# Expert layer rebuilt: gating in four chunks, turned gate weights inside the groups, attention's statistics and loads moved ahead

## The chip, the cores and the metric

The kernel runs on one core of one Trainium2 chip. The metric is the device time of one execution in microseconds (us), as the median of several runs. The core has a matrix engine (PE, with its weight loads PEld), a vector engine (DVE), a scalar engine (ACT), a general engine (POOL) and a queue for transfers (SP). Each engine works through its own list of instructions in order; they wait for each other by semaphores only. The matrix engine's output goes to PSUM, eight banks of 512 f32 values on each of 128 partitions; all other tiles lie in SBUF.

## The reference

The input x is 16 sequences of 256 tokens with 128 channels, all f32. Four layers are each added to x: a selective scan, a layer of experts, a full attention, and six local attention layers with their own feed-forward parts. What the change touches is the second, and the beginning of the third:

```
xn     = layernorm(x)                          # mean and variance of each token over 128 channels
probs  = softmax(xn @ gate_w.T)                # 8 experts for each of 4096 tokens
top two experts of each token; an expert whose count exceeds cap = 1.25 * 4096 / 8 is dropped for all
h      = silu(xn @ w1[e].T + b1[e])
y      = h @ w2[e].T + b2[e]
x      = x + sum over the token's two experts of weight * y
x      = x + attention(layernorm(x))           # 16 heads of 8 channels, with a table of relative biases
```

## The kernel before, in words

X holds all tokens in SBUF for the whole kernel: 32 tiles (TILES) of 128 tokens by 128 channels; a sequence is two tiles (TPS). The layers follow one another as blocks: each block begins when all engines have left the block before, and its semaphores are cleared at the end with another barrier (`Semaphores.clear`, L40 to L42).

`layernorm_stats` (from L96) is a block of its own, called by the expert layer (as e), by attention (as a) and before the local layers (as n). DVE makes bn_stats of 32 tiles (L115), joins the two halves that bn_stats gives in seven small operations (L120 to L129), and POOL raises the variance to the power -0.5 (L140). It ends with the same barrier.

`expert_layer` (L659) then loads W1, W2, B1, B2 and the gate weights Wg, in this order (L718), and works in three stages.

*Gating*, a sequence at a time: DVE normalises its two tiles (L749), PE turns them (`transpose_x`, L852), ACT copies the turned tiles to `xw` (L823), PE makes 8 logits a token from `xw` and Wg (L861), DVE copies these to L (L756), and POOL copies `xw` to XT (L730), where all turned tokens are kept for the experts. PE waits for all five loads before its first transpose. The loop over sequences is a hardware loop (Fori) of pairs.

*Selection*, once, over all 32 tiles (L766 to L789): softmax over the 8 logits with the exponential on ACT (L827); every expert compared with every other, 8 x 8 values a token (L775 to L781), so that `rank` counts the experts above it; counts over tokens on DVE and over partitions by a product with ones on PE (L868); the weights L times the chosen ones and those kept. POOL, ACT and PE wait for it.

*Experts*, in 8 groups of four tiles (TG), each with 8 experts; n = 8r + e counts them. PE's `first` (L875) multiplies 512 tokens by W1 of the expert, ACT's Silu (L835) makes h from it, PE's `second` (L884) multiplies h by W2, and DVE adds it to X times the token's weight in four operations (L804). ps_h, h and ps_y have two buffers each. The order on PE in a group is written out by hand:

```
first(r, 0)
for e in range(E):
    if e + 1 < E:
        first(r, e + 1)
    second(r, e)
```

Then the group's weights, copied by POOL to `gw` (L737), are turned by PE (L898), copied by ACT to gT (L838) and multiplied by B2 (L904), and DVE adds this bias to X (L809).

`full_attention` (L914) calls `layernorm_stats`, then starts its block. SP loads four weights, three small tables (bq, bk, far), two rows (bv, bo) and `near`, 1 MB (L977 to L985). DVE waits for all ten before it places Wq and Wk (L1104). POOL first sets memory: three `ks` tiles (L1013), five `Va` tiles (L1016), and a column of each (L1019). Then POOL's `parts(b)` splits the projections of sequence b into three bf16 terms (L1026 to L1032), SP copies these into stacked tiles (`stack`, L995 to L1004), and PE's first score (L1280) needs the whole stack of sequence 0. DVE's `values(0)` (L1057) waits for all of POOL's memsets, and DVE makes three bf16 terms of `near` beside this (L1110 to L1123).

## Time and profile before

| what | us |
|---|---|
| median of three runs (4611.27 to 4621.48) | 4617.66 |
| the profiled execution, its own time | 4610.12 |
| its span, first to last instruction | 4607.5 |
| PE busy in the span | 4151.5 (90%) |
| DVE busy | 3684.9 (80%) |
| ACT busy | 3309.1 (72%) |
| POOL busy | 2551.7 (55%) |

The profile is that of one execution. The span is 2.6 us shorter than the device time of the same execution. Busy shares are over the whole span, of which the local layers take most; the stages named above lie between 585 and 868 us. PEclk, or granted clock, is the share of TensorE's 2.4 GHz that the chip granted in a stretch: 0.50 is 1.2 GHz. Matrix products of f32 values are issued as two passes, transposes as one, so one product counts as two instructions in a row. In a timeline a row with xN joins N instructions of a kind that follow each other; its duration is from the first start to the last end, so it can overlap the next row a little. What stands in brackets is the engine's idle time before the row, and what ended it.

### The profile page before, as it was taken

Reading aid. Unit: us, or ns where it says so; the run is one execution under the profiler, and the core shown is the slowest. Engines: PE = TensorE matmul, PEld = TensorE weight load, DVE = VectorE, ACT = ScalarE, POOL = GpSimd, SP = SyncE. Lnnn points to the kernel's source line nnn. Section 1 sums busy time; section 2 is a strip of 40 time slices with the busy share of each in tenths; the row PEclk is TensorE's granted clock in tenths of the full one; section 3 lists DMA queues with packets and bytes.
Section 4 is the critical chain, followed back from the end, with each engine's and each line's share of the span. In section 5 each row is a group of like instructions: output and inputs, shape, how many; then the busy total and the mean of one; then the engine's idle time right before and its main releaser. Section 6 shows DMA issues by size and latency. Waiting matters only on the chain. (4 is left out here: it accounts for less than half of the span.)

```text
span 4607.5 us, 147709 instructions
## 1 busy us (share of the span) xinstructions
PE 4151.5 (90%) x58824; PEld 3055.8 (66%) x58824; DVE 3684.9 (80%) x7093; ACT 3309.1 (72%) x6161; POOL 2551.7 (55%) x3050
## 2 busy tenths in 40 slices
PE   6888849499589999999999999999999999899996
PEld 4666636377447776777767777677767777677775
DVE  4999945466478888888878888788878888788884
ACT  5777713266367877888878888788878888788885
POOL 1777710311066665666656666566656666566662
PEclk8999969799799999999999999999999999999998
DMA  1000000233121111111112111121111211111111
GB/s 28 15 15 15 11 10 0 51 59 60 49 47 44 42 34 49 49 34 42 34 47 51 34 42 35 46 52 34 42 47 34 51 34 41 48 34 41 35 37 55
DMA packets 188686, 176.08 MB, mean 38 GB/s; under 512 B 130927, under 2 KB 171128, under 8 KB 177144
## 3 DMA queue, kind: packets, MB, share of 16 engines
q1 hardware_dynamic: 184952, 166.45, 15.1%
q8 instruction: 465, 7.62, 0.7%
q14 instruction: 197, 1.61, 0.1%
q10 hardware_dynamic: 3072, 0.40, 0.1%
HBM read 23.82 MB, written 4.20 MB: 6 GB/s over the span
## 5 line engine op out<-in xcount | busy, mean ns | idle before, releaser
L2228 POOL TENSOR_TENSOR l_qk<-l_qk,l_t 128x512 f32<-128x512 f32 x768 | 972.6, 1272 | 565.9 <-DVE l_t L2045 565.6
L1687 PE MATMUL l_ps_w<-l_Wqkv,l_sT 128*128 128x512 f32 x2304 | 1159.2, 612 | 25.9 <-DMA l_Wqkv<-in_w_qkv_dram 12.0
L2257 POOL TENSOR_TENSOR l_qk<-l_qk,l_rn 128x512 f32<-128x512 f32 x768 | 798.1, 1050 | 21.5
L1873 ACT ACTIVATE l_sq<-l_ps_w 128x512 f32<-128x512 f32 x768 | 460.3, 599 | 226.3 <-PE l_ps_w L1687 220.8
L1687 PEld LDWEIGHTS l_ps_w<-l_Wqkv,l_sT 128*128 128x128 f32 x2304 | 395.5, 192 | 255.9 <-issue 190.0
L2030 DVE TENSOR_REDUCE l_n<-l_sq 128x8 f32<-128x512 f32 x768 | 509.5, 674 | 67.4 <-ACT l_sq L1873 51.3
L1697 PE MATMUL l_ps_t<-ident,l_qk 128*128 128x128 f32 x3072 | 472.3, 276 | 10.3 <-POOL l_qk L2257 4.1
L1697 PEld LDWEIGHTS l_ps_t<-ident,l_qk 128*128 128x128 f32 x3072 | 355.4, 141 | 99.4 <-issue 76.0
L1749 PE MATMUL l_ps_o<-l_PTz,l_Vs 128*64 128x64 f32 x6144 | 404.9, 230 | 8.9 <-issue 7.5
L1749 PEld LDWEIGHTS l_ps_o<-l_PTz,l_Vs 128*64 128x64 f32 x6144 | 314.9, 138 | 124.6 <-ACT l_PTz L1914 78.4
L1749 PE MATMUL l_ps_o<-l_PTz,l_V 128*64 128x64 f32 x6144 | 386.9, 223 | 10.9 <-issue 10.7
L1764 PEld LDWEIGHTS l_ps_o<-l_Wo,l_oT 128*128 128x128 f32 x3072 | 358.0, 192 | 45.6 <-issue 45.6
L642 POOL TENSOR_TENSOR m_dBu<-m_Bs,m_du 128x512 f32<-128x512 f32 x256 | 324.9, 1276 | 99.7 <-ACT m_Bs L535 97.1
L1764 PE MATMUL l_ps_o<-l_Wo,l_oT 128*128 128x128 f32 x3072 | 358.7, 275 | 0.1
L1895 ACT COPY l_kT<-l_ps_t 128x512 f32<-128x512 f32 x384 | 224.1, 584 | 173.3 <-PE l_ps_t L1697 165.4
L1893 ACT COPY l_qT<-l_ps_t 128x512 f32<-128x512 f32 x384 | 224.7, 585 | 150.7 <-PE l_ps_t L1697 138.2
L1749 PEld LDWEIGHTS l_ps_o<-l_PTz,l_V 128*64 128x64 f32 x6144 | 317.5, 139 | 11.9 <-issue 11.9
L2069 DVE TENSOR_REDUCE l_den<-l_ps_s 128x8 f32<-128x512 f32 x384 | 263.6, 687 | 71.3 <-ACT l_ps_s L1902 64.3
L2043 DVE TENSOR_TENSOR l_qk<-l_ps_w,l_ownq 128x512 f32<-128x512 f32 x384 | 263.5, 686 | 70.3 <-ACT l_sq L1873 68.0
L1720 PE MATMUL l_ps_s<-l_kT,l_qT 64*32 64x64 f32 x24576 | 289.7, 225 | 31.9 <-issue 31.7
L577 DVE TENSOR_TENSOR_SCAN m_hs<-m_ps_dA,m_dBu 128x512 f32<-128x512 f32 x256 | 310.4, 1213 | 5.8 <-ACT m_ps_dA L543 5.7
L1720 PEld LDWEIGHTS l_ps_s<-l_kT,l_qT 64*32 64x32 f32 x24576 | 281.5, 105 | 47.7 <-issue 37.4
(284 smaller groups left out, 9508.3 us busy)
## 6 DMA issues: line engine op xcount, KB each, us to landing
l_Vs<-l_V SPq DMA_DIRECT2D x96, 768.0 KB, 5.4
l_Vs<-l_V SPq DMA_DIRECT2D x96, 128.0 KB, 5.3
l_Wqkv<-in_w_qkv_dram SPq DMA_DIRECT2D x12, 768.0 KB, 4.7
m_stack<-m_T SPq DMA_DIRECT2D x192, 32.0 KB, 1.9
a_qs<-a_qs SPq DMA_DIRECT2D x96, 64.0 KB
a_ks<-a_ks SPq DMA_DIRECT2D x32, 192.0 KB
l_xs<-X SPq DMA_DIRECT2D x96, 64.0 KB
l_xf<-X SPq DMA_DIRECT2D x96, 64.0 KB
```

Of the source, the lines that this page charges most:

```text
L577: nc.vector.tensor_tensor_scan(hs[k % 4][:, :, :].rearrange("p j l -> p (j l)"), ps_dA[k % 2][:, :], dBu[k % RING][:, :, :].rearrange("p j ...
L642: nc.gpsimd.tensor_tensor(dBu[k % RING][:, :, :], Bs[k % RING][:, :, :], du[g][:, :].unsqueeze(1).to_broadcast([P, NS, SEQ]), ALU.mult).th ...
L1687: nc.tensor.matmul(ps_w[j % 2][:, :], sT[:, t * P:t * P + P], Wqkv[:, c * CH:c * CH + CH], start=True, stop=True).then_inc(qkv_made, 1)
L1697: ins = nc.tensor.transpose(ps_t[:, x * P:x * P + P], qk[:, 4 * t + c, x * P:x * P + P], ident[:, :])
L1720: ins = nc.tensor.matmul(ps_s[hf][WIN * c:WIN * c + WIN, c0:c0 + 2 * WIN], qT[s][r:r + D, 4 * G + j, w * WIN:w * WIN + WIN], kT[s][r:r + D ...
L1749: ins = nc.tensor.matmul(ps_o[D * y:D * y + D, c0:c0 + P].rearrange("p (e o q) -> p e o q", e=2, o=2)[:, :, odd, :], (V if odd else Vs)[s] ...
L1764: ins = nc.tensor.matmul(ps_o[:, t * P:t * P + P], oT[:, j, t * P:t * P + P], Wo[:, half_l, j, :].rearrange("p a n -> p (a n)"), start=(j ...
L1873: nc.scalar.activation(sq[c % 2][:, :], ps_w[j % 2][:, :], ACT.Square).then_inc(sq_done, 1)
L2030: nc.vector.tensor_reduce(n2[:, t, HC * c:HC * c + HC], sq[c % 2][:, :].rearrange("p (h e) -> p h e", h=HC), AX_X, ALU.add).then_inc(n2_ma ...
L2069: nc.vector.tensor_reduce(den[g % 2][:, :], ps_s[g % 2][:, :].rearrange("p (h k) -> p h k", h=8), AX_X, ALU.add).then_inc(summed, 1)
L2228: nc.gpsimd.tensor_tensor(qk[:, 4 * t + c, :], qk[:, 4 * t + c, :], t2[c % 2][:, :], ALU.add).then_inc(roped, 1)
L2257: nc.gpsimd.tensor_tensor(v, v, rn[:, t, HC * c:HC * c + HC].unsqueeze(2).to_broadcast([P, HC, D]), ALU.mult).then_inc(scaled, 1)
```

## The change

The statistics of the expert layer move into its block. DVE makes them in four chunks of 8 tiles (bn_stats, bn_aggr, plus EPS), and POOL raises each chunk to -0.5. The gate weights are loaded first, and the ten loads of attention are requested behind the expert weights, into tiles that live from here to the end of the kernel (`AttentionInputs`). The normalised tiles are made on POOL, with four buffers; ACT copies the turned tiles straight to XT; the logits of a chunk stay in a PSUM bank of their own, from which the selection reads. The selection is made for each chunk of four sequences, after DVE has made the statistics of all chunks. PE makes `first` of experts 0 and 1 before it sums the counts of the four chunks.

In the groups PE's order becomes second(n), first(n + 2) through all 64, without a break between groups; the gate weights are turned behind expert 2 and the bias products made behind expert 5, and gw and gT have two buffers. ACT's copy stands behind expert 3. DVE makes bn_stats of the group before behind expert 2 of each group, and bn_aggr and the addition behind expert 3; the last group's come at the end. POOL raises these to -0.5, four tiles at a time, for attention, whose own statistics block goes. All hardware loops of the expert layer are written out. The copy of the logits, the copy `xw` and its copy on POOL go.

```diff
-def expert_layer(nc, X, ident, gate_w, w1, b1, w2, b2):
+def expert_layer(nc, X, ident, gate_w, w1, b1, w2, b2, following):
...
-        mean, rstd = sb("mean", [P, TILES]), sb("rstd", [P, TILES])
-        layernorm_stats(nc, X, mean, rstd, "e")
+        stats, mv = sb("stats", [P, TILES, 6]), sb("mv", [P, TILES, 2])
+        var, rstd, root = sb("var", [P, TILES]), sb("rstd", [P, TILES]), sb("root", [P, CT])
...
             @block.sync
             def _(sp):
+                sp.dma_start(Wg[:, :], gate_w).then_inc(gate_in, 16)
                 for dst, src in ((W1[:, :, :], w1.rearrange("e h f -> h e f")), (W2[:, :, :], w2.rearrange("e f g -> f e g")),
-                                 (B1[:, :], b1), (B2[:, :], b2), (Wg[:, :], gate_w)):
+                                 (B1[:, :], b1), (B2[:, :], b2)):
                     sp.dma_start(dst, src).then_inc(loaded, 16)
+                following.request(sp)
 
             @block.gpsimd
             def _(pool):
+                def inverse(c):
+                    at = slice(c * CT, c * CT + CT)
+                    pool.wait_ge(var_ready, c + 1)
+                    nc.gpsimd.tensor_tensor(rstd[:, at], var[:, at], root[:, :], ALU.pow).then_inc(rstd_ready, 1)
+
+                def norm(b):
+                    pool.wait_ge(rstd_ready, b // CS + 1)
+                    need(pool, turned, b - XN + 1)
+                    for t in range(TPS):
+                        at = b * TPS + t
+                        ins = nc.gpsimd.tensor_scalar(xn[b % XN][:, t, :], X[:, at, :], mv[:, at, 0:1], rstd[:, at:at + 1],
+                                                      ALU.subtract, ALU.mult)
+                    ins.then_inc(normed, 1)
+
+                nc.gpsimd.memset(root[:, :], -0.5).then_inc(roots_set, 1)
+                pool.wait_ge(roots_set, 1)
...
-                for e in range(1, E):
...
+                    norm(CS * c)
+                    if c + 1 < CHUNKS:
+                        inverse(c + 1)
+                    if c == 0:
+                        for e in range(1, E):
+                            nc.gpsimd.memset(earlier[:, e, 0:e], 1.0).then_inc(consts, 1)
+                    for b in range(CS * c + 1, CS * c + CS):
+                        norm(b)
                 pool.wait_ge(weighted, 1)
 
...
+                def weights(r):
+                    need(pool, gt_made, r - 1)
+                    nc.gpsimd.tensor_copy(gw[r % 2][:, :, :], L[:, r * TG:r * TG + TG, :]).then_inc(gw_ready, 1)
+
+                def next_inverse(r):
+                    at = slice(r * TG, r * TG + TG)
+                    pool.wait_ge(next_var, r + 1)
+                    nc.gpsimd.tensor_tensor(following.rstd[:, at], var[:, at], root[:, 0:TG], ALU.pow).then_inc(next_rstd, 1)
+
+                weights(0)
+                for r in range(GROUPS):
+                    if r + 1 < GROUPS:
+                        weights(r + 1)
+                    if r:
+                        next_inverse(r - 1)
+                next_inverse(GROUPS - 1)
+                pool.wait_ge(next_rstd, GROUPS)
...
+                def moments(c):
+                    for t in range(c * CT, c * CT + CT):
+                        nc.vector.bn_stats(stats[:, t, :], X[:, t, :]).then_inc(bn_done, 1)
+                    for t in range(c * CT, c * CT + CT):
+                        dve.wait_ge(bn_done, t + 1)
+                        nc.vector.bn_aggr(mv[:, t, :], stats[:, t, :]).then_inc(aggr_done, 1)
+                    dve.wait_ge(aggr_done, c * CT + CT)
+                    at = slice(c * CT, c * CT + CT)
+                    nc.vector.tensor_scalar(var[:, at], mv[:, at, 1], EPS, None, ALU.add).then_inc(var_ready, 1)
+
+                k = Chain(dve, pick)
+
...
+                for c in range(CHUNKS):
+                    dve.wait_ge(logits_made, CS * c + CS)
+                    choose(c)
...
+                def next_moments(r):
+                    dve.wait_ge(bias_added, r + 1)
+                    for t in range(r * TG, r * TG + TG):
+                        nc.vector.bn_stats(stats[:, t, :], X[:, t, :]).then_inc(next_bn, 1)
+
+                def next_spread(r):
+                    dve.wait_ge(next_bn, r * TG + TG)
+                    for t in range(r * TG, r * TG + TG):
+                        nc.vector.bn_aggr(following.mv[:, t, :], stats[:, t, :]).then_inc(next_aggr, 1)
+                    dve.wait_ge(next_aggr, r * TG + TG)
+                    at = slice(r * TG, r * TG + TG)
+                    nc.vector.tensor_scalar(var[:, at], following.mv[:, at, 1], EPS, None, ALU.add).then_inc(next_var, 1)
+
+                for r in range(GROUPS):
+                    for e in range(E):
+                        update(r, e)
+                        if r and e == 2:
+                            next_moments(r - 1)
+                        if r and e == 3:
+                            next_spread(r - 1)
+                    add_bias(r)
+                next_moments(GROUPS - 1)
+                next_spread(GROUPS - 1)
 
...
+                def expo(c):
+                    act.wait_ge(lowered, c + 1)
+                    at = slice(c * CT, c * CT + CT)
+                    nc.scalar.activation(L[:, at, :], L[:, at, :], ACT.Exp).then_inc(exp_done, 1)
+
+                for b in range(SEQS):
+                    keep_turned(b)
+                    if b % CS == 2 and b > CS:
+                        expo(b // CS - 1)
+                expo(CHUNKS - 1)
+                act.wait_ge(loaded, 16 * 4)
+
...
+                def keep_weights(r):
+                    act.wait_ge(gt_made, r + 1)
+                    need(act, bias_made, r - 1)
...
-                experts(0)
-                with act.Fori(1, GROUPS) as r:
-                    experts(r)
+                        hidden(r, e)
+                        if e == 3:
+                            keep_weights(r)
...
+                def logits(b):
+                    pe.wait_ge(xt_ready, b + 1)
...
+                        c0 = (b % CS * TPS + t) * E
+                        ins = nc.tensor.matmul(ps_chunk[b // CS][:, c0:c0 + E], XT[:, b, t * P:t * P + P], Wg[:, :], start=True, stop=True)
...
-                transpose_x(0, 0)
...
+                def turn_weights(r):
                     pe.wait_ge(gw_ready, r + 1)
...
-                experts(0)
-                with pe.Fori(1, GROUPS) as r:
-                    experts(r)
+                pe.wait_ge(loaded, 16 * 4)
+                first(0, 0)
+                first(0, 1)
+                pe.wait_ge(counted, CHUNKS)
+                for c in range(CHUNKS):
+                    ins = nc.tensor.matmul(ps_c[:, 0:E], ones[:, :], counts[:, c, :], start=(c == 0), stop=(c == CHUNKS - 1))
+                ins.then_inc(summed, 1)
+                for n in range(GROUPS * E):
+                    r, e = divmod(n, E)
+                    second(r, e)
+                    if n + 2 < GROUPS * E:
+                        first(*divmod(n + 2, E))
+                    if e == 2:
+                        turn_weights(r)
+                    if e == 5:
+                        bias(r)
         sem.clear()
...
+class AttentionInputs:
...
+    def request(self, sp):
+        for dst, src in self.parts + self.rest:
+            sp.dma_start(dst, src).then_inc(self.loaded, 16)
+        with self.nc.allow_non_contiguous_dma(reason="small"):
+            for dst, src in self.small:
+                sp.dma_start(dst, src).then_inc(self.loaded, 16)
+
+
+def full_attention(nc, X, ident, inputs):
...
-        mean, rstd = sb("mean", [P, TILES]), sb("rstd", [P, TILES])
-        layernorm_stats(nc, X, mean, rstd, "a")
...
-                for i, w in enumerate((w_q, w_k, w_v, w_o)):
-                    sp.dma_start(W[:, i, :], w).then_inc(loaded, 16)
...
-                sp.dma_start(near[:, :, :], bass.AP(tensor=table.tensor, offset=0, ap=[[1, P], [SPAN, H], [1, P]])
-                             ).then_inc(loaded, 16)
                 sp.wait_ge(ones_set, STACKS)
...
+        expert_layer(nc, X, ident, a["gate_w"], a["e_w1"], a["e_b1"], a["e_w2"], a["e_b2"], inputs)
+        full_attention(nc, X, ident, inputs)
```

`choose(c)` holds the same operations as the selection before, each on 8 tiles; `update`, `add_bias`, `first`, `second` and `hidden` are those of before with constant places. `next_inverse` and `inverse` use the same power operation. Attention's block keeps all else.

## Rows read from the trace of the kernel before

**Rows 1.** Busy time by stage (columns: PE, PEld, DVE, ACT, POOL, PEclk, DMA).

```profile
585.27:610.21 24.94, 0.00 (x0) 0.00 (x0) 9.81 (x44) 0.00 (x0) 6.15 (x11) 0.51 0.16 44
610.21:649.96 39.75, 21.90 (x96) 20.05 (x96) 11.14 (x44) 5.96 (x16) 6.40 (x16) 0.50 0.00 0
649.96:666.60 16.64, 0.59 (x2) 0.50 (x2) 15.23 (x15) 0.42 (x1) 0.03 (x1) 0.50 0.00 0
666.60:805.90 139.30, 132.15 (x736) 92.51 (x736) 77.67 (x264) 49.74 (x73) 1.65 (x8) 0.98 0.00 0
805.90:839.21 33.31, 0.00 (x0) 0.00 (x0) 8.67 (x39) 0.00 (x0) 20.86 (x15) 0.52 0.20 44
839.21:868.11 28.90, 5.52 (x20) 4.05 (x20) 14.21 (x18) 2.42 (x6) 12.77 (x8) 0.62 0.27 46
```

**Rows 2.** Timeline, 575 to 650 us: starts of steps.

```profile
586.87 1.95 DVE L115 BATCH_NORM_STATS2 stats_e<-X  x8 [1.60 <-PEq L42]
...
596.58 5.43 POOL L140 TENSOR_TENSOR e_rstd<-var_e,half_e 128x32 f32<-128x32 f32 x1 [9.92 <-DVE var_e L129]
...
610.21 0.69 PE L852 MATMUL e_ps_x<-ident,e_xn 128*128 128x128 f32 x2 [25.40 <-DMA e_Wg<-in_gate_w_dram]
```

**Rows 3.** Timeline of DVE in the scan's preparation and in a local layer.

```profile
20.99 1.64 DVE L237 BATCH_NORM_STATS2 m_stats<-X 128x6 f32<-128x128 f32 x8
...
1357.68 0.25 DVE L2104 BATCH_NORM_AGGREGATE l_mv<-l_stats 128x2 f32<-128x6 f32 x2
```

**Rows 4.** Groups by line and shape, POOL (columns: busy us, mean ns, idle before).

```profile
L2234 POOL TENSOR_SCALAR l_n<-l_n 128x32 f32<-128x32 f32 x192 | 61.5, 320 | 162.9 <-DVE l_n L2030 155.0
...
L634 POOL TENSOR_TENSOR m_du<-m_DELTA,m_UC 128x256 f32<-128x256 f32 x32 | 25.1, 785 | 3.0 <-DVE m_DELTA L605 3.0
...
L229 POOL TENSOR_TENSOR m_rstd<-m_var,m_half 128x8 f32<-128x8 f32 x4 | 6.6, 1654 | 22.0 <-DVE m_var L249 22.0
```

**Rows 5.** Timeline of the selection, 650 to 666 us.

```profile
650.42 0.42 DVE L767 TENSOR_TENSOR e_L<-e_L,e_top 128x256 f32<-128x256 f32 x1
...
654.90 2.29 DVE L776 TENSOR_TENSOR e_level<-e_L 128x2048 f32<-128x2048 f32 x1
...
665.18 0.59 PE L868 MATMUL e_ps_c<-e_counts,e_ones 128*128 128x8 f32 x2 [15.46 <-DVE e_counts L783]
```

**Rows 6.** Timeline, POOL's cast beside a cast of DVE.

```profile
851.79 1.66 DVE L1121 CAST a_nearb<-a_near 128x2048 bf16<-128x2048 f32 x1
852.31 1.61 POOL L1026 CAST a_QK<-a_QKf 128x512 bf16<-128x512 f32 x1
```

**Rows 7.** Timeline of the expert groups; the last row is six groups on.

```profile
670.82 1.24 PE L884 MATMUL e_ps_y<-e_W,e_h 128*128 128x128 f32 x8 [0.41 <-ACT e_h L835]
...
679.76 1.05 PE L884 MATMUL e_ps_y<-e_W,e_h 128*128 128x128 f32 x8
...
680.86 1.13 DVE L804 SCALAR_TENSOR_TENSOR X<-e_ps_y,e_L,X 128x128 f32<-128x128 f32 x4 [0.63 <-PE e_ps_y L884]
...
681.52 2.10 PE L884 MATMUL e_ps_y<-e_W,e_h 128*128 128x128 f32 x16
...
685.80 1.98 PE L875 MATMUL e_ps_h<-e_XT,e_W 128*128 x4
...
787.98 1.99 PE L875 MATMUL e_ps_h<-e_XT,e_W 128*128 x4
```

**Rows 8.** Timeline from the end of attention's statistics to its first score.

```profile
823.29 10.40 POOL L1013 MEMSET a_ks<- 11x4096 bf16 x3 [0.89 <-POOLq L42]
...
838.33 0.38 POOL L1019 MEMSET a_Va<- 128x32 f32 x5
839.21 0.39 DVE L1104 COPY a_Wp<-a_W 128x256 f32<-128x256 f32 x1 [22.39 <-DMA a_near<-in_table_dram]
...
845.76 0.61 POOL L1026 CAST a_QK<-a_QKf 128x512 bf16<-128x512 f32 x1 [7.05 <-ACT a_QKf L1165]
...
868.14 0.37 PE L1280 MATMUL a_ps_s<-a_ks,a_qs 72*128 72x256 bf16 x1 [19.85 <-DMA a_ks<-a_ks]
```

More of the change, by code:

```diff
@@ L724, in _ @@
                 pool.wait_ge(consts, 2)
-                for e in range(1, E):
-                    nc.gpsimd.memset(earlier[:, e, 0:e], 1.0).then_inc(consts, 1)
-                def turn(b, s, last):
-                    pool.wait_ge(xw_ready, b + 1)
-                    nc.gpsimd.tensor_copy(XT[:, bass.ds(b, 1), :].rearrange("p a l -> p (a l)"), xw[s][:, :]).then_inc(xt_ready, 1)
-                sequences(pool, turn)
-                pool.wait_ge(weighted, 1)
-                def group(r):
-                    need(pool, gt_made, r)
-                    nc.gpsimd.tensor_copy(gw[:, :, :], L[:, bass.ds(r * TG, TG), :]).then_inc(gw_ready, 1)
@@ L739, in _ @@
-                group(0)
-                with pool.Fori(1, GROUPS) as r:
-                    group(r)
+                for c in range(CHUNKS):
[7 more added lines that the diff above has]
+                        norm(b)
@@ L752, in turn @@
-                def turn(b, s, last):
-                    if not last:
-                        norm(b + 1, 1 - s)
-                    dve.wait_ge(logits_made, b + 1)
-                    nc.vector.tensor_copy(L[:, bass.ds(b * TPS, TPS), :],
-                                          ps_l[:, 0:TPS * E].rearrange("p (t e) -> p t e", t=TPS)).then_inc(logits_ready, 1)
-                norm(0, 0)
-                sequences(dve, turn)
-                dve.wait_ge(logits_ready, SEQS)
-                dve.wait_ge(consts, 2 + E - 1)
@@ L817, in _, with keep_turned @@
+                for r in range(GROUPS):
[8 more added lines that the diff above has]
+                next_spread(GROUPS - 1)
             @block.scalar
             def _(act):
-                def turn(b, s, last):
+                def keep_turned(b):
@@ new lines, in _, with hidden @@
+                expo(CHUNKS - 1)
+                act.wait_ge(loaded, 16 * 4)
+                def hidden(r, e):
+                    n = E * r + e
+                    act.wait_ge(h_made, n + 1)
+                    need(act, y_made, n - 1)
+                    nc.scalar.activation(h[e % 2][:, :], ps_h[e % 2][:, :], ACT.Silu, bias=B1[:, e:e + 1]).then_inc(h_ready, 1)
+                def keep_weights(r):
+                    act.wait_ge(gt_made, r + 1)
+                    need(act, bias_made, r - 1)
+                    nc.scalar.copy(gT[r % 2][:, :], ps_x[0:E, :]).then_inc(gt_ready, 1)
@@ L851, in transpose_x @@
                     for t in range(TPS):
[L852 removed]
+                        ins = nc.tensor.transpose(ps_xn[b % 2][:, t * P:t * P + P], xn[b % XN][:, t, :], ident[:, :])
                     ins.then_inc(turned, 1)
[L855 to L859 removed]
+                def logits(b):
+                    pe.wait_ge(xt_ready, b + 1)
@@ L866, in _ @@
-                sequences(pe, turn)
-                pe.wait_ge(counted, 1)
-                nc.tensor.matmul(ps_c[:, 0:E], ones[:, :], counts[:, :], start=True, stop=True).then_inc(summed, 1)
-                pe.wait_ge(xt_ready, SEQS)
-                pe.wait_ge(weighted, 1)
+                pe.wait_ge(gate_in, 16)
+                transpose_x(0)
+                for b in range(SEQS):
+                    if b + 1 < SEQS:
+                        transpose_x(b + 1)
+                    logits(b)
@@ L886, in second @@
                     ins.then_inc(y_made, 1)
-                def experts(r):
-                    first(r, 0)
-                    for e in range(E):
-                        if e + 1 < E:
-                            first(r, e + 1)
-                        second(r, e)
+                def turn_weights(r):
                     pe.wait_ge(gw_ready, r + 1)
```

200 lines of the change are left out of this document (87 added, 113 removed).

## The prediction

> **What bounds the kernel now.** I read the stages first [rows 1]. They take 282.8 us of a span of 4607.5; everything the change touches lies between the last update of the scan (585.27) and attention's first score (868.14), and the other stages keep their code. In these rows the reader is to see which engine is full. Only the expert groups have one: PE busy 132.15 of 139.30 us. In the gating PE is busy 21.90 of 39.75 at half clock, in the selection DVE works alone (15.23 of 16.64), and in two stretches of 24.9 and 33.3 us PE does nothing. So most of this part is a chain of steps, and what is worth something is laying one over another.
>
> Next come the starts of steps [rows 2]. DVE takes the statistics from 586.87 (1.6 us of barrier behind the scan), POOL's power follows at 596.58 for 5.43 us, and PE's first transpose starts at 610.21, with the gate weights' load, the last of five, named as what it waited for. The statistics before attention are the same 16 us again.
>
> **Gating, statistics.** Removed: one pass over 32 tiles, the power of 128x32, a barrier, and the wait for the loads. Added, per chunk of 8 tiles: 8 bn_stats, in 1.64 us [rows 3]; 8 bn_aggr, two of which take 0.25, so 1.0; waits and the addition, 0.3. That is 2.95 us a chunk, and DVE makes all four before it selects: variances at 589.8, 592.8, 595.7 and 598.7. The power of 128x8 takes 1.65 [rows 4]. The gate load is now first in SP's queue. The ten loads for attention stand behind the expert weights; nothing queued on SP waits behind them inside the expert layer, whose 150 us cover them, so I cost them at nothing. Without that cover they cost what they do now, 16 us from 823.29 to 839.21 [rows 8].
>
> **Gating, norms on POOL.** 32 tensor_scalar of 128x128 move from DVE to POOL; the copies of XT leave POOL, since ACT writes XT directly, and the copies of the logits leave DVE. The trace has no such POOL operation. From below, a POOL tensor_scalar of 128x32 takes 0.32 us; from above, a two-input product of 128x256 takes 0.785 [rows 4]. I take 0.40, near the lower row, as it has one input. A chunk on POOL is then 8 x 0.40 + 1.65 = 4.85 us, and the norms would be done near 609. PE needs 21.90/16 = 1.37 us a sequence at half clock [rows 1], 5.5 a chunk, so logits would be complete near 612 to 613.
>
> **Selection.** 256 elements wide an operation takes 0.42 us, 2048 wide 2.29 [rows 5]: 0.16 + 1.04 ns an element. In a chunk, the narrow ones (64) cost 0.23 and the wide ones (512) 0.69, plus 0.03 for the wait on each result. Eight narrow ones at 0.2 to 0.26, five wide at 0.6 to 0.72 and the turn through ACT for the exponential (0.4) make 5.8 us, four times 23.2, against 16.6 before. More work, since fixed costs are paid four times, but three chunks run beside PE. DVE is free at 598.7, so it ends at 621.9 if fed; with 1 us for collisions with POOL, 622.9.
>
> Collisions: POOL's cast of 128x512 takes 0.61 us alone [rows 8], but 1.61 beside a cast of DVE [rows 6]. Norms beside DVE's selection may stretch likewise. The Trainium skill, GPSIMD Engine Reference, Specifications, says that GpSimd shares its SBUF interfaces with VectorE, with contention where VectorE has two SBUF inputs or runs in a two-port mode. By that rule the selection's two-input comparisons hit every norm made after 599; the rows show such a slowing, but not for a norm. It is the first rival.
>
> The counting product took 0.59 for its two passes [rows 5]; four of them have eight, so about 2.1. The first `second` starts at 625.0. It started at 670.82 before [rows 7], since the first two `first` products and Silu's table load came after the weights; now they lie under the last chunk. **Saved: 45.8 us.**
>
> **Expert stream.** From `second` to `second` takes 1.76 us (679.76 to 681.52), PE without a gap [rows 7]. The row at 681.52 has 16 passes, two `second`s, in 2.10, against 1.05 for one; by the starts a `second` has 0.90 of the period and a `first` 0.86. A group takes (787.98 - 685.80)/6 = 17.03 us, so 3 us beyond 8 x 1.75: transposes, a turn through ACT, bias products, and a `first` pair whose Silu nobody covers. Now transposes and bias stand between products that are ready: 0.43 + 0.90 = 1.33 more a group. PE's work after 625.0 is 64 x 0.90 + 62 x 0.86 + 8 x 1.33 = 121.5; with `second` at 0.89 when it is not first in a run, 120.8. I add 2 for the start at half clock (granted 0.50, 1.2 of 2.4 GHz, in the two stages before [rows 1]; the idle between logits and counts should leave it there): 122.8.
>
> I cost the statistics for attention inside the groups at nothing: DVE updates in 1.13 of each 1.76 us and waits 0.63 [rows 7]. 4 bn_stats (0.85) after expert 2 and 4 bn_aggr with an addition (0.9) after expert 3 delay it; `second` n+2 needs update n only some 2.6 us after `second` n ended, 1.4 more than an update needs. Without that cover they would cost 1.7 a group. ACT's copy of the weights stands behind hidden 3, and hidden 4 is ready some 0.2 us before PE asks: narrow, see the second rival. The POOL power of four tiles has nobody behind it but the last.
>
> **Tail and barrier.** After PE: the update 1.25, bias 0.8, four bn_stats 0.95, aggregation and addition 0.9, power about 1.1 (bounded by 1.65 for 128x8), barrier 0.9: 5.9 us to attention's start. Stream and tail make 128.7; before, from 670.82 to attention's start at 823.29 [rows 8], 152.5. **Saved: 23.8** (some 11.5 in the stream, 12.3 behind it, the second pass of statistics).
>
> **Attention's start.** Here the gain is less than the wait shows. DVE waited until 839.21, with the table's load named; with the load early it starts at once. But POOL's memsets run from 823.29 to 838.71, 15.42 us [rows 8], and are unchanged: `parts` stands behind them on POOL and `values` waits for them, so they are late next. `parts(0)` began 22.47 us after the stage's start, now 15.42. From there the first score came 22.38 later and should again; the near table has four operations 2048 wide behind the memsets on DVE, at 2.3 us [rows 5], and is ready earlier. Start to score: 37.8 against 44.85. **Saved: 7.0.** DVE now works beside the memsets. From below this costs 0; from above, 3.8 us of DVE work at the cast's ratio of 2.6 costs 2.3. I take 0, as most of a memset lies beside nothing. On the other side, fewer casts beside `parts(0)` may give up to 3 back.
>
> **Sum.** 45.8 + 23.8 + 7.0 = 76.6 us. Against the profiled execution (4610.12, span 4607.5) that makes 4533.5. It lies 7.5 below the median of the three runs shown, 4617.66, so against that I forecast 4541.
>
> **Rivals.**
> - *POOL bounds the gating.* At 0.785 a norm and stretched beside DVE a chunk takes POOL about 11 us instead of 4.85; norms end near 631, counts near 638, 15 us later: 4556. For it: the cast row [rows 6]. Against: DVE waits for the norms, so POOL runs alone in just those times. What the Trainium skill says (GPSIMD Engine Reference, Key points: the shared interfaces) would add to this rival, and to no term of the sum.
> - *The groups stay at 17 us*, because hidden 4 or a delayed update holds PE once in each: 8 x 1.69 = 13.5 us: 4554.
> - *The early loads do nothing*, because memsets and `parts` stretch to fill the old time: 7 us: 4548.
> - *Slower.* The place is the norm on POOL. The power of 128x32 takes 5.43 us and of 128x8 1.65, 0.16 us an element; if a tensor_scalar with two per-partition operands ran like that, 128 elements would take 20 us, 32 of them 640, and the kernel some 5180 us. From 3.0 us a norm on (32 x 3.0 + 6.6 of powers + 7.8 behind them, from 589.8, is about 77 later than 622.9) the change is no gain. Against: the 0.32 us of the 128x32 tensor_scalar [rows 4].
>
> **How the numbers follow.** Forecast 0.66, POOL-bound gating 0.15, long groups 0.12, early loads without effect 0.04, slow norm 0.03, a third of it about at the break-even. A measurement of this kernel tells 0.2%, 9 us, from no change. Faster 0.97, same 0.01, slower 0.02. Low end: no loss to the clock (2), an easier `parts(0)` (3), collisions below 1, and 6 for the spread of runs, then a few for terms overstated: 4526. High end: the first rival and 6 of spread, 4562.
>
> **What would show it.** Right: counts near 623; variances 3 us apart; DVE without idle from 587 to 623; groups at 15.3 us with no PE gap at their borders; attention's start near 754 and the first score some 38 us later, with POOL's memsets before `parts`. The forecast is wrong if a POOL norm takes over 0.7 us in the mean, if a PE gap recurs in each group, or if the unchanged stages behind the first score move by more than 2 us.

## The result, and the profile after

The changed kernel takes 4563.43 us (median of 4 runs, 4562.05 to 4571.63), beside 4619.57 of the kernel before on the same chip: ratio 0.9883, 95% interval [0.9862, 0.9904]. It is faster by 54 us of 4617.66, where 76.6 were forecast; 4563.4 lies above 4541, and just above the 4562 at which the range ended. The profiled execution took 4563.17 us (span 4561.4) against 4610.12 (4607.5).

The stages first, by windows: columns as in [rows 1].

```profile
585.20:602.40 17.20, 6.02 (x26) 5.28 (x26) 9.26 (x69) 1.86 (x5) 13.24 (x23) 0.55 0.70 147
602.40:633.70 31.30, 19.26 (x75) 15.72 (x75) 20.46 (x52) 7.37 (x18) 20.95 (x24) 0.50 0.01 1
635.30:761.10 125.80, 125.80 (x734) 91.10 (x733) 84.11 (x324) 46.37 (x70) 8.47 (x15) 0.99 0.00 1
761.10:767.00 5.90, 0.00 (x1) 0.00 (x0) 3.51 (x16) 0.00 (x0) 1.01 (x1) 0.78 0.00 0
767.00:806.10 39.10, 6.87 (x20) 5.04 (x20) 21.56 (x18) 2.42 (x6) 28.69 (x21) 0.59 0.21 34
```

In the experts' stream PE is now busy for all of 125.80 us. In the second row, the gating from the first selection on, no engine is busy for the whole stretch, but POOL is busy without a break until its last norm ends. The timeline of the gating shows that:

```profile
594.65 6.25 POOL L729 TENSOR_SCALAR e_xn<-X,e_mv,e_rstd 128x128 f32<-128x128 f32 x8
...
597.84 0.69 PE L900 MATMUL e_ps_x<-ident,e_xn 128*128 128x128 f32 x2 [0.21 <-POOL e_xn L729]
...
602.40 0.23 DVE L786 TENSOR_REDUCE e_top<-e_ps_l 128x8 f32<-128x64 f32 x1 [6.51 <-PE e_ps_l L907]
...
606.99 0.22 DVE L789 TENSOR_REDUCE e_total<-e_L 128x8 f32<-128x64 f32 x1 [4.11 <-ACT e_L L868]
...
611.37 11.98 POOL L729 TENSOR_SCALAR e_xn<-X,e_mv,e_rstd 128x128 f32<-128x128 f32 x14
...
635.38 1.84 PE L930 MATMUL e_ps_y<-e_W,e_h 128*128 128x128 f32 x7
```

Eight norms in 6.25 us are 0.78 us each, where I had 0.40; over all 32 the mean is 0.84, since the later ones lie beside DVE's selection. PE waits for POOL ahead of each transpose, so a sequence comes every 1.56 us and the last logits at about 625.6, not 613. The first `second` starts at 635.38 (forecast 625.0, before [rows 7] 670.82). At 606.99 there is a second wait: DVE sat 4.11 us behind ACT's exponential, which stands on ACT behind the copy of the third sequence of the next chunk.

The timeline of attention's start answers to [rows 8]:

```profile
767.07 10.70 POOL L1082 MEMSET a_ks<- 11x4096 bf16 x3 [1.06 <-POOLq L42]
767.10 3.62 DVE L1173 COPY a_Wp<-a_W 128x256 f32<-128x256 f32 x1 [2.18 <-PEq L42]
...
770.70 3.62 DVE L1112 TENSOR_SCALAR a_xn<-X,a_mv_in,a_rstd_in 128x128 f32<-128x128 f32 x2
...
782.96 0.60 POOL L1095 CAST a_QK<-a_QKf 128x512 bf16<-128x512 f32 x1
...
806.17 0.37 PE L1349 MATMUL a_ps_s<-a_ks,a_qs 72*128 72x256 bf16 x1 [18.23 <-DMA a_ks<-a_ks]
```

`parts(0)` follows the memsets directly, as forecast, and the first score is at 806.17, 39.1 us after the start. It came at 868.14 before, so up to here 62.0 us are saved.

The span fell by 46.1 only. From the first score to the end of attention (the first bn_stats of the next statistics) the profile has 374.2 us, and 354.0 before, with not a line of that loop changed. What PE waited for there, by total, times and longest, in the changed kernel:

```profile
PE a_ps_s L1349 <- DMA a_ks<-a_ks: 31.5, 13, 18.2
PE a_ps_t L1367 <- ACT a_PT L1257: 12.9, 17, 2.8
```

and in the kernel before:

```profile
PE a_ps_s L1280 <- DMA a_ks<-a_ks: 21.1, 3, 19.9
```

The one long wait is that of the first score. Behind it PE now waits for the copies of the stacks 12 times, 13.3 us in all, where it had 2 waits and 1.2 us. That is 12.1 of the 20.2 us. Another 3.9 stand in PE's waits for ACT's `a_PT` (12.9 against 9.0), 1.3 in one wait for the small copies from `a_mb`, and 2.9 in PE's own busy time (338.27 against 335.41, at a granted clock of 0.97 against 0.98). The traffic of the SyncE queue in a stretch of 280 us inside attention (870 to 1150), packets, MB and share of 16 engines, changed kernel first:

```profile
q1 hardware_dynamic: 11825, 14.21, 36.3%
```

```profile
q1 hardware_dynamic: 13026, 15.57, 35.8%
```

So 0.363 x 16 x 280 / 11825 = 0.138 us a packet after, 0.123 before: the same copies are 12% slower. What did change is where their tiles lie. `mv_in` of 256 bytes a partition takes the place of `mean` of 128, and in the compiled programs every tile of attention from `nearb` on begins 128 bytes later: `QK` and the stacks at 128 past a multiple of 256, where they began at a multiple. Behind attention, 3385.4 us became 3381.1; over the profiled executions of this study those stages take 3371 to 3385, so I read nothing in it.

### The profile page after: what moved, and what is told of

The parts are those of the page before. It is cut to its first block and busy times, and to the rows that moved or that the text cites. A ratio compares the mean times of both kernels' runs of the same rounds, so it can differ in the third digit from the quotient of the medians.

```text
span 4561.4 us, 146871 instructions
## 1 busy us (share of the span) xinstructions
PE 4151.4 (91%) x58830; PEld 3056.0 (67%) x58830; DVE 3686.5 (81%) x7146; ACT 3310.8 (73%) x6164; POOL 2579.3 (57%) x3075
## 5 line engine op out<-in xcount | busy, mean ns | idle before, releaser
L1818 PE MATMUL l_ps_o<-l_PTz,l_V 128*64 128x64 f32 x6144 | 386.9, 223 | 12.1 <-issue 12.1
L1789 PEld LDWEIGHTS l_ps_s<-l_kT,l_qT 64*32 64x32 f32 x24576 | 280.5, 105 | 43.7 <-issue 33.4
```

Of the source, the lines that this page charges most:

```text
L1789: ins = nc.tensor.matmul(ps_s[hf][WIN * c:WIN * c + WIN, c0:c0 + 2 * WIN], qT[s][r:r + D, 4 * G + j, w * WIN:w * WIN + WIN], kT[s][r:r + D ...
L1818: ins = nc.tensor.matmul(ps_o[D * y:D * y + D, c0:c0 + P].rearrange("p (e o q) -> p e o q", e=2, o=2)[:, :, odd, :], (V if odd else Vs)[s] ...
```

## The experiments

Milestones of each profiled execution (us; "start" is from the start of the last instruction of the last `second` to the first score, "attention" from there to its end), and the ratio of the times to those of the kernel before beside it, with the 95% interval. Each stage is read from one execution. Where two ratios differ by less than their intervals are wide, the step is argued from the stage and not shown by the time.

| kernel | first `second` | start | attention | ratio, interval |
|---|---|---|---|---|
| before | 670.8 | 65.5 | 354.0 | |
| before_shift64 | 670.0 | 65.6 | 369.8 | 1.0025 [1.0016, 1.0034] |
| before_shift128 | 670.3 | 66.8 | 377.7 | 1.0037 [1.0024, 1.005] |
| before_shift256 | 670.2 | 66.2 | 353.1 | 1.0008 [0.9999, 1.0017] |
| after | 635.4 | 45.4 | 374.2 | 0.9883 [0.9862, 0.9904] |
| after_again | 633.8 | 44.3 | 375.6 | 0.9903 [0.9885, 0.992] |
| after_gap384 | 634.0 | 43.7 | 358.8 | 0.9869 [0.9854, 0.9883] |
| norms_split | 629.1 | 43.9 | 382.9 | 0.9902 [0.9888, 0.9916] |
| gap_split | 628.6 | 42.7 | 357.8 | 0.9855 [0.9838, 0.9872] |
| gap_exp | 632.6 | 43.0 | 360.7 | 0.9873 [0.9857, 0.9889] |
| gap_keep | 634.2 | 45.2 | 357.7 | 0.9866 [0.9849, 0.9882] |
| gap_late | 634.3 | 49.8 | 358.2 | 0.9881 [0.9863, 0.9898] |
| memsets_ahead | 634.6 | 35.4 | 360.7 | 0.9852 [0.9835, 0.9868] |
| combined | 626.4 | 36.1 | 356.0 | 0.984 [0.9827, 0.9854] |

### The place of the tiles

**after_again.** No edit.

> The changed kernel, unaltered, a second time beside the kernel before. What is open: from the first score to the statistics after attention took 354.0 us before and 374.1 after, though not a line of it was changed. Theory (a fixed property of the changed program, the place of its tiles): 374 us again, within 2, the stack copies' wait of PE again some 31 us over 13 waits, time about 4563. Rival (chance of one execution): the stretch comes out at 354 to 364 in this execution and the time at 4543 to 4553.

Attention took 375.6 us, with 14 waits for the stacks (30.8 us). It is no chance of one execution.

**before_shift128.** One unused tile in the kernel before; **after_gap384** has one in the changed kernel:

```
         mean, rstd = sb("mean", [P, TILES]), sb("rstd", [P, TILES])
+        sb("gap", [P, 32])
         layernorm_stats(nc, X, mean, rstd, "a")
...
+        sb("gap", [P, 96])
         Wp = sb("Wp", [P, 2, P])
```

> The kernel before with an unused tile of 128 bytes a partition ahead of attention's tiles, which moves the stacks of q and k from 0 to 128 bytes past a multiple of 256, where the changed kernel has them. No instruction is changed. Theory (the place of the tiles slows the copies between them): attention from the first score to its end takes about 372 us in place of 354.0, PE's waits for the stacks rise from 21 us to over 28, the time is 15 to 20 us above the kernel before. Rival (the phase in which attention starts, or chance): 354 us and the same time within 3 us.

> The changed kernel with an unused tile of 384 bytes a partition ahead of attention's own tiles, so that the stacks of q and k begin at a multiple of 256 bytes again, 512 past their place in the kernel before; the local part's tiles are where the changed kernel has them. Theory (place of the tiles): the stretch from the first score to attention's end falls from 374.1 to about 356, the time by 15 to 20 us to about 4545. Rival (the phase in which attention starts): 374 us and 4563, unchanged within 3 us.

Both came out by the theory. In before_shift128 the same instructions at other addresses took 377.7 us (372 were expected), and PE's waits and the queue (the same 280 us) read:

```profile
PE a_ps_s L1281 <- DMA a_ks<-a_ks: 33.6, 12, 18.7
```

```profile
q1 hardware_dynamic: 12223, 14.41, 37.4%
```

That is 0.137 us a packet: the changed kernel's rate, in the kernel before. And after_gap384 gives it back:

```profile
PE a_ps_s L1350 <- DMA a_ks<-a_ks: 16.9, 2, 15.9
```

Attention is 358.8 us there (356 were expected), with one wait left beside that of the first score, and 0.122 us a packet. On its chip the gap took the median from 4557.93 (after_again) to 4543.64, 14 us. The 4.8 us that are left against the kernel before stand mostly in PE's waits for ACT's `a_PT`, 12.9 us as in `after` against 9.0: the gap does not remove them, and their cause stays open. The unused tile shifts all tiles behind it together, so which of them counts, the source of the copies or their target, is not told apart.

**before_shift256, before_shift64.** The same edit with [P, 64] and [P, 16].

> Control: the kernel before with an unused tile of 256 bytes a partition in place of 128, so the stacks begin at a multiple of 256 again but not where they were. Theory (what counts is whether the rows of 512 bytes begin at a multiple of 256): attention from the first score to its end 354 us as in the kernel before, PE's waits for the stacks 21 us or less, time unchanged within 0.1%. Rival (any added tile, or the place within 512, costs): 360 us or more.

> The kernel before with an unused tile of 64 bytes a partition: the stacks begin 64 bytes past a multiple of 256. With 128 bytes that stretch took 377.6 us and the time rose by 0.37%. Theory (a row that does not begin at a multiple of 256 needs one more piece whatever the remainder): 372 to 380 us, time 0.3 to 0.4% up. Rival (64 bytes cost another amount, for instance more pieces of smaller size): outside of 368 to 384 us; no cost at all is a third case.

The control stayed at 353.1 us (and 0.123 us a packet), so it is not the added tile. With 64 bytes attention took 369.8 us, below the 372 to 380 of the theory, and the ratio rose by 0.25%, below its 0.3 to 0.4. In the 280 us a packet took 0.137 us at either offset. Over the whole of attention, the same work in each kernel, it took 0.124 us in the kernel before, 0.134 at 64 and 0.139 at 128, so 64 bytes cost less there; the intervals of the two ratios overlap, so the times do not settle it. The Trainium skill (DMA: Bandwidth & Descriptors, How a descriptor splits into AXI transactions) says that the first transaction of a descriptor which does not start 256-byte aligned begins at the boundary below, and that the bytes before the start are fetched too and cost beats (of 32 bytes). By that rule a row of 512 bytes has 20 beats in place of 16 at an offset of 128, and 18 at 64, estimates of mine from its table. The trace agrees in the sign, and over the whole of attention in the order of the two offsets; the size is less, 12% and 8% a packet.

### The gating

**norms_split.** The norms of every second sequence go to DVE, `xn` has 16 buffers in place of 4, and each exponential but the last stands one sequence later on ACT.

```
+                for c in range(CHUNKS):
+                    moments(c)
+                    if c:
+                        norm(CS * (c - 1) + 1)
+                        norm(CS * (c - 1) + 3)
+                norm(CS * (CHUNKS - 1) + 1)
+                norm(CS * (CHUNKS - 1) + 3)
...
-                    pe.wait_ge(normed, b + 1)
+                    pe.wait_ge(normed_dve if b % 2 else normed, b // 2 + 1)
```

> The changed kernel with the norms of every second sequence of the gating on DVE (16 of 32), xn in 16 buffers in place of 4, and the exponential of a chunk one sequence later. Theory (POOL's norms of 0.78 us in place of my 0.40 set the pace of the gating): the logits end near 610 in place of 625.6, DVE's 9.2 us of moments, some 5 of norms and 4 x 5.8 of selection become the bound, the first second matmul goes from 635.4 to 626 or 627, the time falls by 8 to 9 us. Rival (the pace is set by PE at half clock and ACT's copies, POOL only happens to be named): the logits end no earlier than 620 and the time falls by less than 4 us.

```profile
603.18 5.53 POOL L730 TENSOR_SCALAR e_xn<-X,e_mv,e_rstd 128x128 f32<-128x128 f32 x6
603.21 1.17 DVE L811 TENSOR_SCALAR e_xn<-X,e_mv,e_rstd 128x128 f32<-128x128 f32 x4 [3.48 <-POOL e_rstd L723]
...
629.08 2.05 PE L944 MATMUL e_ps_y<-e_W,e_h 128*128 128x128 f32 x8
```

The logits ended near 615 and the first `second` came 6.3 us sooner than in the profile of the changed kernel: POOL's norms set the pace, and the rival falls. It is 2 to 3 us short of the expectation, because DVE's last norms wait for POOL's inverses (3.48 us). But the time did not fall (median 4562.08, after_again 4557.93 on the same chip): attention rose to 382.9 us. Of the 8.7 us that this is above `after`, 6.6 are PE's own busy time in that stretch (344.87 against 338.27, at a granted clock of 0.95 against 0.97); PE's waits for the stacks are nearly the same (32.4 against 31.5). Why the clock was lower in this execution no run shows.

**gap_split.** The gap, and on POOL each inverse right behind the first norms:

```
+                for i in range(SEQS // 2):
+                    norm(2 * i)
+                    if i + 1 < CHUNKS:
+                        inverse(i + 1)
```

> The changed kernel with the stacks at multiples of 256 bytes (the 384-byte gap), the norms of every second sequence on DVE, xn in 16 buffers, and each inverse of the chunks' deviations right behind one norm pair on POOL. The first second matmul came at 629.1 us with the norms split alone, where DVE sat 1.64 and 3.48 us behind POOL's late inverses. Theory (the gating is now bound by DVE's own work): first second matmul at 625 us, 9 us before the kernel with the gap alone (634.0), attention from its first score to its end 359 us as with the gap alone, time 4534 to 4537. Rival (what the gating gains is lost again in attention, as in the run with the norms split alone, where that stretch took 382.8 us): attention at 364 us or more and the time within 3 us of 4543.6.

With the gap attention is 357.8 us, so the gain of the gating stays by the profile: 5.4 us. The ratio fell by 0.0014, 6 us, within the intervals. The first `second` came at 628.6, though, not 625. DVE was ready for the selection at 601.5, but sat 2.62 us behind the exponential, whose place on ACT is one sequence later, as in norms_split.

**gap_exp.**

```
-                    if b % CS == 2 and b > CS:
+                    if b % CS == 0 and b:
                         expo(b // CS - 1)
```

> The kernel with the gap, norms all on POOL as in the change, with the exponential of a chunk behind the copy of the first sequence of the next chunk in place of its third. DVE sat 4.11, 3.40, 1.67 and 0.32 us behind it in the four chunks. Theory (the last chunk's logits come at 625.6, so only what delays the last selection counts): DVE's selection of the last chunk starts 2.3 us earlier, the first second matmul at 631.7 in place of 634.0, time 2 us down. Rival (all 9 us of these waits are on the path): 626 or less.

The four waits went from 4.09, 3.38, 1.67 and 0.32 to 0.32 each, and the first `second` from 634.0 to 632.6, so only the last chunk counts, and the rival falls. Even of these 1.4 us only 0.6 are the selection's, by the start of the counting product (632.31 to 631.68). The other 0.8 came of the clock: that product took 1.06 us in place of 1.88, with 0.84 granted in the stretch around it (631.6 to 634) in place of 0.50. The time shows no gain (ratio 0.9873, with the gap alone 0.9869). The gain is less than 2.3 us, because the selection now lies beside the norms. The last row of POOL's norms, gap_exp and after_gap384:

```profile
610.50 13.21 POOL L729 TENSOR_SCALAR e_xn<-X,e_mv,e_rstd 128x128 f32<-128x128 f32 x14
```

```profile
610.05 11.95 POOL L729 TENSOR_SCALAR e_xn<-X,e_mv,e_rstd 128x128 f32<-128x128 f32 x14
```

Fourteen norms took 1.3 us more, 11%. That is the collision I had feared. But in after_gap384 the selection already lies beside some of them: the first eight norms took 0.78 us each there, the last fourteen 0.85, and in gap_exp 0.94, which is 21% above 0.78. A single norm took up to 1.84 us in gap_exp and 1.66 in `after`.

**pool_rates.** The kernel with the gap, and 32 extra POOL instructions on scratch tiles, none of whose results is used (one execution, read for its durations only):

```
+                    for i in range(4):
+                        n = (32, 64, 128, 256, 128, 128, 128, 128)[r]
+                        dst, src = cols(n)
+                        if r < 4:
+                            ins = nc.gpsimd.tensor_scalar(dst, src, s1, s2, ALU.subtract, ALU.mult)
...
+                        ins.then_inc(probed, 1)
+                        pool.wait_ge(probed, 4 * r + i + 1)
```

> The kernel with the gap, with POOL doing 32 extra instructions on scratch tiles in the course of the experts' groups, four each of: the norm (subtract one value of a partition, multiply by another) on 32, 64, 128 and 256 columns, the same on 128 columns with two constants, one multiplication by a value of a partition on 128 columns, a copy of 128 columns, a product of two tiles of 128 columns. The smallest of each four is read, undisturbed by DVE. Theory (POOL's norm costs by the column, about 5.5 ns over some 0.1 us): 0.3, 0.45, 0.79 and 1.5 us for the four widths, and under 0.5 us with constants, where the two values of the partition are what costs. Rival (a fixed cost of the values of the partition): 128 columns 0.79, 256 columns under 1.1, 32 columns over 0.5. Third (the constants cost as much): 0.7 to 0.8 with constants too; then only copy and product are cheaper.

Groups by shape (busy us, mean ns; 770 is the norm, 772 with two constants, 774 one multiplication, 778 the product, 776 the copy):

```profile
L770 POOL TENSOR_SCALAR e_xn<-e_XT,e_mv,e_rstd 128x256 f32<-128x256 f32 x4 | 4.9, 1221 | 0.3
L770 POOL TENSOR_SCALAR e_xn<-e_XT,e_mv,e_rstd 128x128 f32<-128x128 f32 x4 | 3.2, 794 | 0.3
L772 POOL TENSOR_SCALAR e_xn<-e_XT 128x128 f32<-128x128 f32 x4 | 2.6, 643 | 0.3
L774 POOL TENSOR_SCALAR e_xn<-e_XT,e_rstd 128x128 f32<-128x128 f32 x4 | 2.4, 602 | 0.3
...
L770 POOL TENSOR_SCALAR e_xn<-e_XT,e_mv,e_rstd 128x32 f32<-128x32 f32 x4 | 1.9, 472 | 0.3
L778 POOL TENSOR_TENSOR e_xn<-e_XT 128x128 f32<-128x128 f32 x4 | 1.8, 454 | 0.2
...
L776 POOL COPY e_xn<-e_XT 128x128 f32<-128x128 f32 x4 | 1.2, 292 | 0.2
```

No theory was right as it stood. The norm costs (1221 - 472)/224 = 3.34 ns a column over a fixed 0.365 us; my figures of 5.5 and 0.1 had the parts wrong, and the fixed one decides at 128 columns. The two values of the partition cost 0.15 us against constants, and a tensor_scalar with constants costs 0.19 more than a product of two tiles.

### The stream and attention's start

**gap_keep.**

```
-                        if e == 3:
+                        if e == 4:
                             keep_weights(r)
```

> The kernel with the gap, with ACT's copy of the turned gate weights of a group behind the fifth hidden layer of the group in place of the fourth. My forecast had a group at 15.34 us; 15.74 was measured, with PE waiting 0.32 us on ACT's hidden layer at the fourth second of each group. Theory (the copy of the weights delays that hidden layer): stream from the first to the last second 125.7 us down to 123.0 to 123.5. Rival (the group is long by DVE's moments or by PE's own matmuls): the stream stays at 125 us or more.

The stream from first to last `second` took 125.6 us, with the gap alone 125.7. So the 0.32 us that the view names a group cost nothing, and my theory falls. PE has no gap in a group of `after`, where the rows at its border read:

```profile
752.18 0.60 PE L938 MATMUL e_ps_x<-ident,e_gw 128*8 128x128 f32 x4
752.62 1.06 PE L930 MATMUL e_ps_y<-e_W,e_h 128*128 128x128 f32 x8
...
757.97 1.15 PE L945 MATMUL e_ps_b<-e_B,e_gT 8*128 8x128 f32 x8
759.05 2.05 PE L930 MATMUL e_ps_y<-e_W,e_h 128*128 128x128 f32 x16
```

From start to start the transposes hold PE for 0.44 and the bias for 1.08 us, where I had 0.43 and 0.90; and a group takes 15.74 us (742.23 to 757.97).

**gap_late.**

```
-                following.request(sp)
...
+                inputs.request(sp)
                 sp.wait_ge(ones_set, STACKS)
```

> The kernel with the gap, with attention's ten loads issued by SP at the start of attention, as in the kernel before, in place of the expert stage. This undoes one part of the change. By my forecast the loads make DVE wait some 7 us at attention's start. Theory: from the last second matmul to the first score 43.7 us becomes 50 to 52, time 6 to 8 us up. Rival (the start of attention is bound by POOL's memsets of 16 us, under which the loads are hidden): 43.7 to 46 us and less than 3 us of time.

```profile
779.78 0.72 DVE L1174 COPY a_Wp<-a_W 128x256 f32<-128x256 f32 x1 [15.67 <-DMA a_far<-in_table_dram]
...
809.77 0.37 PE L1350 MATMUL a_ps_s<-a_ks,a_qs 72*128 72x256 bf16 x1 [17.65 <-DMA a_ks<-a_ks]
```

The start is 6.1 us longer (49.8), and the ratio 0.0012 up, 5.5 us, within the intervals. By the profile the early loads bring about what was forecast for them (7.0).

**memsets_ahead.** The stacks of k and the values move to attention's inputs, at multiples of 256 bytes, and POOL sets one of them in each group:

```
+                    if r < 3:
+                        pool.wait_ge(gw_ready, r + 2)
+                        need(pool, next_rstd, r)
+                    following.prepare(nc, pool, r)
+                following.prepare(nc, pool, GROUPS)
```

> The changed kernel with the tiles of k's stacks and of the values allocated with attention's inputs (at multiples of 256 bytes) and their 13 memsets issued by POOL one to a group inside the expert stage, in place of the start of attention, where they take 16 us. Theory (the first score hangs on POOL's parts of q and k, which stand behind the memsets, and DVE's copies end only with POOL's memset): from the last second matmul to the first score 43.7 us becomes 33 to 35, DVE's copy of the weights 0.4 us in place of 3.6, stream in the experts' groups up by less than 1 us, time 8 to 10 us below the kernel with the gap alone. Rival (the copies of the stacks and the loads set the first score): 40 us or more.

```profile
766.63 0.39 DVE L1186 COPY a_Wp<-a_W 128x256 f32<-128x256 f32 x1 [2.25 <-PEq L42]
...
795.68 0.37 PE L1362 MATMUL a_ps_s<-a_ks,a_qs 72*128 72x256 bf16 x1 [17.51 <-DMA a_ks<-a_ks]
```

The start fell by 8.3 us to 35.4 (the ratio by 0.0017, 8 us, within the intervals), a little over the expected 33 to 35, the stream stayed at 125.7, and DVE's copy takes 0.39 us where it took 3.62 beside a memset. So the start was bound by the memsets, for these 8.3 us. On one chip the medians bear the three steps out, as far as four runs each can: 4541.44 for gap_keep, whose edit moved nothing, 4534.77 for gap_split, 4535.68 for memsets_ahead and 4547.86 for gap_late.

**combined.** The edits of gap_split (with the stacks aligned as in memsets_ahead) and memsets_ahead, and another place for the exponentials:

```
-                    if b % CS == 2 and b > CS:
+                    if b in (5, 11, 15):
                         expo(b // CS - 1)
```

> All that the runs support together: the changed kernel with the stacks at multiples of 256 bytes, the norms of every second sequence on DVE with xn in 16 buffers, the exponentials behind sequences 5, 11, 15 and the last, and attention's memsets in the expert stage. Theory (the gains lie in different stages and add): first second matmul at 626.5, from the last second to the first score 35.4, attention 359 us, time 4543.6 less 7.5 less 8 = 4528, ratio to the kernel before 0.983. Rival (a gain of one stage is lost in the next): 4533 or more, ratio 0.9845 or more.

```profile
626.42 2.05 PE L948 MATMUL e_ps_y<-e_W,e_h 128*128 128x128 f32 x8
...
789.05 0.37 PE L1375 MATMUL a_ps_s<-a_ks,a_qs 72*128 72x256 bf16 x1 [18.15 <-DMA a_ks<-a_ks]
```

The first `second` (626.4) is where it was expected, the start 0.7 us longer, attention 3 shorter. The median, 4531.47 us, lies between theory and rival; its ratio, 0.984, beats both kernels. Against after_gap384 (0.9869) it is 13 us, and against gap_exp on the same chip 14.0.

## Why the prediction was wrong, point by point

The direction was right, and so was the order of what the parts bring. The size was 30 us too large by the profile (76.6 against 46.1), from four terms:

| term | forecast | measured | short by |
|---|---|---|---|
| gating and selection, first `second` at | 625.0 | 635.4 | 10.4 |
| stream and tail to attention's start | 128.7 | 131.7 | 3.0 |
| start to the first score | 37.8 | 39.1 | 1.3 |
| attention behind the first score | unchanged | +20.2 | 20.2 |

The stages behind give 4.3 us back, by the spread of executions: 14.7 + 20.2 - 4.3 = 30.6, which is the 30.5 but for rounding.

- **The step that failed most** is one the sum did not contain: that "the other stages keep their code", and so their time. I counted instructions, DMAs and queues of every moved step, but not the addresses that a new tile shifts. Shown in both directions: 128 bytes put into the kernel before make attention 23.8 us longer, and 384 put into the changed one make it 16.9 shorter than after_again. Some 4 to 5 us of the 20.2 stay with the gap, in PE's waits for ACT, and are open. The forecast named this outcome as a sign of its failure, without a cause.
- **The norm on POOL** was mis-sized: 0.40 taken, 0.78 measured with DVE out of the way and 0.84 in the mean of 32, about the upper of my two bounds (0.785). I placed it near the lower row, a tensor_scalar of 128x32 at 0.32 us, as if four times the columns cost 0.08; scaled by columns from that row and from the product it would have come out between 0.39 and 1.28. The first rival had the price, but not the size of the collisions: the norms ended near 623 and not 631 (by its own 11 us a chunk even 634), so it would have put the counts at 638; they came at 633.6. The cast row had shown a factor of 2.6; a single norm reached 2.1 (1.66 us), but few were met, and the mean norm lost 8% (0.84 against 0.78).
- **The exponential's place on ACT** I had taken as a turn of 0.4 us in each chunk. It waited for copies of the next chunk's sequences, which POOL delayed. Alone it is worth 0.6 us, or 1.4 with the clock of that execution.
- **Statistics:** a chunk took 2.3 us, not 2.95 (variances at 588.8 to 595.7). The 8 bn_aggr took 0.62. No gain came of it, since POOL was behind.
- **Groups:** PE without a gap, 15.74 us against 15.34. The second rival (17 us) falls. The moments for attention lie hidden in the groups, as said.
- **Tail** 6.0 us against 5.9. **Memsets** 15.96 against 15.42, `parts` right behind them, as said. The cost of DVE beside them, taken as 0, was hidden; it is 0 on the path, though a single copy took nine times as long. From `parts(0)` to the first score it took 23.21 us against 22.38, so nothing of the 3 us came back that fewer casts beside it might have given.
- **Loads:** 6.1 us against 7.0. The third rival falls. **The slow norm** falls: 0.84, not 3.0.

## What to carry to other kernels

An allocation is part of a change: when a tile is added or resized ahead of tiles that DMAs copy inside SBUF, look at what their addresses become modulo 256, and keep the remainder with a filler tile. For a new shape of instruction, take a fixed part and a part by the column from two rows of the same operation, or stay in the middle of the bounds. And before giving work to the idle engine, compare its whole share with the time at hand: at 0.78 us a norm POOL fed PE a sequence every 1.56 us, while DVE does four norms in 1.2 us.

## What the runs showed of the hardware

- SBUF-to-SBUF copies with rows of 512 bytes took, over the whole of attention, 0.139 to 0.143 us a packet when tiles began 128 bytes past a multiple of 256 (four runs), 0.134 at 64 (one run), and 0.123 to 0.126 at a multiple: 16 to 24 us in this attention. Part of this is PE's own: in before_shift128 it was busy for 343.57 us in place of 335.41, at a granted clock of 0.96 in place of 0.98.
- A one-input operation of DVE (copy, tensor_scalar) that starts beside a POOL memset ended only with it: 3.62 us in place of 0.39. The subtraction with two inputs beside the same memsets took 2.28, as it does without them (2.28 in memsets_ahead). The Trainium skill (GPSIMD Engine Reference, Specifications) names contention of POOL with DVE's two-port mode and with two SBUF inputs of DVE. The wait of the copy would fit the first, but no row says in which mode the copy ran; beside a memset the trace shows nothing of the second.
- Beside two-input work of DVE it was POOL that lost, which agrees with the second: `parts`' difference took 3.08 us in place of 1.16, and a norm up to 1.84 in place of 0.78 (21% in the mean of the last fourteen in gap_exp).
